# Moving five loads of a graph-attention and expert kernel to ScalarE's DMA queue

**Profile.** The page is one execution under the profiler, slowest core; times in us unless marked ns, Lnnn a source line. Parts: engine busy times, 40 slices in busy tenths (PEclk is TensorE's granted clock), DMA queues, the critical chain, the costliest instruction groups (busy, mean ns, idle before and its releaser), DMA issues.

```text
span 130.4 us, 1815 instructions; the slowest of 8 cores (129.8 to 130.4 us)
## 1 busy us (share of the span) xinstructions
PE 125.2 (96%) x534; PEld 65.8 (50%) x534; DVE 78.7 (60%) x277; ACT 82.1 (63%) x184; POOL 26.3 (20%) x33
## 2 busy tenths in 40 slices
PE   5999998999999999999999999999999999999990
PEld 2655964765754444354466444554454444454530
DVE  1958998897799495779538360079657240172232
ACT  3118775494569797697849784756691852874430
POOL 3035690033030640700330300020300000300030
PEclk9999999999999999999999999999999999999999
DMA  4999400000000000000002000000020000020002
GB/s 101 211 304 317 176 8 0 0 0 0 0 0 5 0 3 0 0 0 0 0 0 85 0 0 0 0 3 0 0 85 0 0 3 0 0 80 0 0 0 80
DMA packets 2041, 4.76 MB, mean 37 GB/s; under 512 B 232, under 2 KB 488, under 8 KB 2032
## 3 DMA queue, kind: packets, MB, share of 16 engines
q1 hardware_dynamic: 2016, 4.64, 11.2%
q10 hardware_dynamic: 16, 0.02, 0.1%
HBM read 3.61 MB, written 1.05 MB: 36 GB/s over the span
## 4 chain that ended last, share of the span: by engine, by line
PE 85%; DVE 9%; ACT 2%; issue 1%; DVEq 0%
PE Y L476 22%; PE Z L467 21%; PE Z L453 6%; PE Z L457 5%; PE Z L454 5%; PE Y L356 4%; ACT scores L501 2%; PE F L396 2%; PE F L391 2%; PE F L432 1%; PE F L371 1%; PE F L403 1%; PE F L379 1%; PE F L375 1%; DVE stat_a L591 1%
## 5 line engine op out<-in xcount | busy, mean ns | idle before, releaser
L467 PE MATMUL Z<-h,e 128*128 128x512 f32 x64 | 32.6, 595 | 0.0
L476 PE MATMUL Y<-h,eo 128*128 128x512 f32 x64 | 31.7, 597 | 0.0
L582 ACT ACTIVATE h_relu<-Z,t_col,s_col 128x512 f32<-128x512 f32 x32 | 24.4, 775 | 8.4 <-PE Z L467 7.1
L575 ACT ACTIVATE h<-Z,t_col,s1u_col 128x512 f32<-128x512 f32 x32 | 24.3, 774 | 6.7 <-PE Z L457 6.7
L778 DVE TENSOR_TENSOR h<-h_relu,route 128x512 f32<-128x512 f32 x32 | 21.5, 700 | 10.4 <-ACT h_relu L582 6.5
L467 PEld LDWEIGHTS Z<-h,e 128*128 128x128 f32 x64 | 11.8, 190 | 8.6 <-issue 6.2
L476 PEld LDWEIGHTS Y<-h,eo 128*128 128x128 f32 x64 | 11.5, 190 | 9.0 <-issue 6.6
L356 PE MATMUL Y<-steady 128*128 128x512 bf16 x39 | 11.5, 442 | 1.4 <-DVE steady L761 1.4
L821 POOL TENSOR_TENSOR residual<-residual,y_bias 128x512 f32<-128x512 f32 x4 | 5.1, 1266 | 36.0 <-ACT residual L537 36.0
L453 PE MATMUL Z<-x_hi,e_hi 128*128 128x512 f16 x32 | 12.2, 382 | 0.0
L454 PE MATMUL Z<-x_hi,e_lo 128*128 128x512 f16 x32 | 12.1, 379 | 0.0
(11 more groups left out here) (159 smaller groups left out, 181.4 us busy)
## 6 DMA issues: line engine op xcount, KB each, us to landing
tok_in<-in_tok_dram SPq DMA_DIRECT2D x3, 384.0 KB, 10.3
out_dram<-out_sb SPq DMA_DIRECT2D x4, 256.0 KB, 2.0
e1t<-in_e1t_dram SPq DMA_DIRECT2D x1, 512.0 KB, 7.8
e<-in_e_dram SPq DMA_DIRECT2D x1, 512.0 KB, 9.0
eo<-in_eo_dram SPq DMA_DIRECT2D x1, 512.0 KB, 10.8
packed<-in_pack_dram SPq DMA_DIRECT2D x1, 265.0 KB, 4.6
tok_in<-in_tok_dram SPq DMA_DIRECT2D x1, 256.0 KB, 3.0
packed<-in_pack_dram SPq DMA_DIRECT2D x1, 168.5 KB, 2.5
```

Of the source, the lines that this page charges most:

```text
L467: pe.matmul(Z2[:, i % 2, :], e2[:, e, :], h1[d][:, :], start=True, stop=True).then_inc(s.z2_done, 1)
L476: pe.matmul(Y[:, :], eo[:, e, :], h2[d][:, :], start=(e == 0), stop=(e == NE - 1)).then_inc(s.y_done, 1)
L575: act.activation(h1[d][:, :], Z1[:, i % 2, :], ACT.Relu, bias=t_col[:, 0, e:e + 1], scale=s1u_col[:, e:e + 1]).then_inc(s.h1_ready, 1)
L582: act.activation(h2_relu[i % RELU_DEPTH][:, :], Z2[:, i % 2, :], ACT.Relu, bias=t_col[:, 1, e:e + 1], scale=s_col[:, 1, e:e + 1]).then_inc ...
```

**Old kernel.**

| what | before |
|---|---|
| time, median of 3 runs | 132.16 us (132.08 to 136.38) |
| the profiled execution's own time | 132.2 us |
| its span (slowest core) | 130.4 us |
| span of the 8 cores | 129.8 to 130.4 us |
| TensorE busy | 125.2 us, 96% |
| ScalarE busy | 82.1 us, 63% |
| VectorE busy | 78.7 us, 60% |
| GpSimd busy | 26.3 us, 20% |
| read from HBM, written | 3.61 MB, 1.05 MB |

**Computes.**

```python
x = x + gnn(layernorm(x), adj)     # attention inside chunks of 64 positions
x = x + ffn(layernorm(x))          # 8 experts, three layers each
# gnn
Wh = h @ W
e = leaky(Wh @ a, 0.2)
scores = softmax(blocks * e, axis=-1)        # blocks: the 64 x 64 diagonal blocks of adj
out = scores @ Wh
y = leaky(out @ W1 + b1, 0.01)
y = leaky(y @ W2 + b2, 0.01)
z = y @ W3 + b3 + out
z = layernorm(z) * ln_g + ln_b
# ffn
w = softmax(mean(x, axis=0) @ Wr + br)       # one weight for each position and expert
h = relu(bn(x @ W1[e] + b1))
h = relu(bn(h @ W2[e] + b2))
y = sum over e of w[e] * (h @ Wo[e] + bo[e])
```

**Patch.** Four loads leave the sync engine's queue for ScalarE's: x of group 0 and the second part of the packed weights go ahead of rows there, the second and third expert layers' weights (e2, eo) behind it. The first `leaky1` stage of ScalarE gets a wait for the packed weights.

```diff
         @block.sync
         def _(sp):
             sp.dma_start(packed[:, 0:PACK_FIRST], pack[:, 0:PACK_FIRST]).then_inc(s.w_landed, 16)
-            sp.dma_start(tok_in[0][:, 0:GB * P], tok[0][:, 0:GB * P]).then_inc(s.x0_landed, 16)
             sp.dma_start(tok_in[0][:, GB * P:], tok[0][:, GB * P:]).then_inc(s.tok0_landed, 16)
-            sp.dma_start(packed[:, PACK_FIRST:], pack[:, PACK_FIRST:]).then_inc(s.pack_landed, 16)
             sp.dma_start(tok_in[1][:, :], tok[1]).then_inc(s.tok1_landed, 16)
             sp.dma_start(flat(e1t), e1t_in).then_inc(s.e1_landed, 16)
-            sp.dma_start(flat(e2), e2_in).then_inc(s.e2_landed, 16)
             sp.dma_start(tok_in[2][:, :], tok[2]).then_inc(s.tok2_landed, 16)
-            sp.dma_start(flat(eo), eo_in).then_inc(s.eo_landed, 16)
             sp.dma_start(tok_in[3][:, :], tok[3]).then_inc(s.tok3_landed, 16)
...
         @block.scalar
         def _(act):
+            act.dma_start(tok_in[0][:, 0:GB * P], tok[0][:, 0:GB * P]).then_inc(s.x0_landed, 16)
+            act.dma_start(packed[:, PACK_FIRST:], pack[:, PACK_FIRST:]).then_inc(s.pack_landed, 16)
             act.dma_start(rows_sb[:, :], rows).then_inc(s.rows_landed, 16)
+            act.dma_start(flat(e2), e2_in).then_inc(s.e2_landed, 16)
+            act.dma_start(flat(eo), eo_in).then_inc(s.eo_landed, 16)
...
                 if name == "leaky1":
+                    if i == 0:
+                        act.wait_ge(s.pack_landed, 16)
                     act.wait_ge(s.mlp1_done, g + 1)
```

**Estimate beforehand.** TensorE, busy 96% of the span, was taken as the bound, its steady work starting after the first groups' score chain. A 2.1 us shift plus 0.3 us made 132.16 + 2.4 = 134.6 us, range 132.9 to 136.5.

**Outcome.** Change in run time: +6.4%.

| what | before | after |
|---|---|---|
| median | 132.12 us (131.86 to 136.38, 4 runs) | 140.44 us (139.94 to 141.17, 4 runs) |
| ratio to before | | 1.064, 95% interval 1.058 to 1.071 |
| the profiled execution's own time | 132.2 us | 139.94 us |
| span of the slowest core | 130.4 us | 138.1 us |
| span of the 8 cores | 129.8 to 130.4 us | 132.9 to 138.1 us |

The change makes the kernel 8.3 us slower. Medians here are over all executions; a ratio can leave out those in which one die's cores ran at a lower clock, or which took over 1.5% more than the shortest of their kernel, so that a ratio and two medians need not agree. Five loads stand in ScalarE's queue after the change: four were moved there, and rows was there before.

A forecast was written before the change was run, and what follows sets the result against it.

The forecast's parts named there:

- That the time would get worse, through rows: ScalarE's queue: rows, third behind x of group 0 and small weights, delay VectorE's bias split; slower, close to the 2% line.
- When rows land: Kernel start, ScalarE's queue: rows, third behind 256 KB and 265 KB, land at 6.2 to 8 us, likely 6.8.
- From the split to the first weighing: VectorE's split to GpSimd's power end: 4.4 us, from 6.8 to 11.2; first weighing was at 9.15, shift 2.1 us after slack.
- TensorE's wait and shared bandwidth, 0.3 us: Added to the start's shift: 0.3 us for TensorE's wait and for later loads sharing bandwidth.
- Bandwidth: Later loads sharing bandwidth: priced within the 0.3 us that also covers TensorE's wait.
- The way to the other side: ScalarE's queue gets a fair share, rows land by 5 us, slack absorbs nearly all, time 132.5 us; no separate chance given.

**Why the prediction was wrong.**

**Main cause.** The kernel became slower because the 16 KB load rows was put behind 521 KB of other loads in ScalarE's queue, and VectorE's list has a stage that reads it (the split of a bias) ahead of the first group's statistics. With that load made late alone, in the kernel before and with all loads in one queue, the kernel took 140.6 us, against 140.4 for the full change and 132.2 before. The lateness costs twice. First, it delays the scores of group 0, by 3 to 5 us on cores that keep their clock (spans of 132.9, 133.9 and 135.4 us after the change, 129.8 to 130.4 before). Second, it leaves TensorE idle in a stretch that warm-up matmuls had filled before, for 2.6 to 4.1 us on five of the eight cores. On these five the granted clock then fell to 0.50 (1.2 GHz), for up to 13.5 us, and that cost up to 5.2 us more. On the slowest core the two are 2.9 and 5.2 us. The time is that of the slowest of eight cores.

**That the time would get worse, through rows.** Right. The prediction held that rows, third in ScalarE's queue, would hold up the bias split and with it everything behind it in VectorE's in-order list. With only that stage moved behind the first weighing, and all loads as in the change, the kernel took 134.4 to 137.0 us in four executions, against 140.4; with the change and rows issued first it took 135.0 to 137.4.

**When rows land.** The prediction said 6.2 to 8 us, likely 6.8, from the landing of one load on one core before. The bias split, which waited for them, began between 7.1 and 9.6 us over the eight cores, at 7.09 on the slowest. The likely value was 0.3 us too early for that core, and two cores, at 8.8 and 9.6 us, lay well outside.

**From the split to the first weighing.** The prediction took 4.4 us from the split to the end of GpSimd's power, and 0.7 us of slack behind it. The 4.4 us were right (7.09 to 11.50 on the slowest core). The slack came from another core: on this one it had been 0.4 us. So the first weighing shifted by 2.9 us, from 8.75 to 11.63, where 2.1 us was forecast.

**TensorE's wait and shared bandwidth, 0.3 us: the step that failed.** The prediction added 0.3 us for TensorE's wait and for later loads sharing bandwidth, with no row behind it. TensorE's wait alone cost 5.2 us on the slowest core, by comparison with another core of the same execution whose bias split began at the same time and whose clock held (first expert layer at 42.95 against 37.75 us). The same stretch of matmuls, from the transposition of probabilities to the small network's second layer, took 13.9 us on the slowest core, where it had taken 7.7 before; on the core whose clock held it took 7.6 both times. The prediction counted idle time of TensorE as time that passes, and not as something after which its clock falls. The Trainium skill, in "TensorE: Matmul & The Clock Gate", section "What's actually happening", says that the gate of TensorE's clock follows how busy the engine has been and passes half of the pulses when it is idle. The trace agrees on the fall: the granted clock of the slowest core was 0.50 from 15.4 us on, right behind 2.98 us without a matmul. It stayed there until 28.9 us, although TensorE had no idle time in that stretch.

**Bandwidth.** The same term held the price of shared bandwidth. With only the second part of the small weights and the later layers' weights moved to ScalarE's queue, and rows and x of group 0 where they had been, the kernel took 136.2 us, ratio 1.031 (1.028 to 1.034): x of group 0 then took 3.5 to 6.0 us to land, against 2.9 to 3.3. The prediction said of the queues only that the loads share the transfer engines, and used that for rows and not for the loads that stayed. The Trainium skill, in "DMA: Bandwidth & Descriptors", section "Issuing engines are not separate DMA queues", says that transfers begun by different engines run on the same 16 DMA engines and interleave there. These landing times agree. In the changed kernel this second cost doesn't show in the total, since late rows alone already gave as much; that the wait for rows hides it is likely and was not measured. It shows once rows are put right: with rows first, or with the bias split moved, no execution took less than 134.4 us.

**The way to the other side.** It said that rows could land by 5 us and the time be 132.5 us. The bias split did start by 4.6 us with rows issued first, and the time was 135.0 to 137.4 us. So this case was mispriced too, for want of the loads that the second queue makes late and of TensorE's slow start, which lasted longer on three of eight cores.

**Left open.** Warm-up matmuls added to fill the idle stretch brought 140.4 to 139.2 us with the changed loads, and 140.6 to 139.3 us with rows late in one queue. They kept the clock on some cores only. So the split of the loss into 3 to 5 us of delay and up to 5 us of clock rests on comparing cores within an execution, and not on a kernel in which the clock held on all eight. Over one profiled execution each of the four kernels in which group 0's scores wait for late rows, the change among them, the granted clock fell on all 15 cores on which TensorE had been idle for 2.2 us or more there. It fell on two of the 17 with 1.8 us or less, and what decided on those two wasn't settled. Nor was it settled which of the loads in the second queue makes the others late.

**What to carry to other kernels.**

Moving a load to another queue also moves whatever stands behind it there: look up who reads the small load that becomes the last in line, and what follows that reader in its engine's in-order list. Moving bulk loads to a second queue also lets them start earlier: with three weight loads moved, two of them, of 512 KB, were issued at 1.7 and 2.2 us in place of 3.6 and 4.9 (on one core), and the load that the start waits for landed later. So it is worth trying to hold such loads back until the urgent ones have landed; that was not run here. Where the start is bound by latency, price a wait of TensorE by what its clock does afterwards, and take the slowest core rather than one core's sum.

**What was not expected of the hardware.**

After 2.98 us without a matmul, TensorE's granted clock was 0.50 for 13.5 us of unbroken work (core 2 of the changed kernel, 15.4 to 28.9 us). With rows late in one queue and more warm-up, one core's clock fell after only 1.06 us of idle time while another's held after 1.49 us.

At the start of a kernel, matmuls can run at half speed with a granted clock of 1.00 in the record. With rows issued first, eight warm-up matmuls took 3.29 us on core 0 and 1.89 us on core 2. The row of core 0 for that stretch is

```profile
5.00:13.40 8.40, 7.69 (x28) 1.00 0.95 295
```

so this cost, 3.3 us by the second transposition, has to be read from the matmuls' durations and not from the clock column. On core 0 it followed 0.71 us of idle time at about 6 us, but another core of the same execution was idle for 0.86 us there and reached full speed early. A slow start that lasts longer also moves the warm-up later: in the changed kernel it left TensorE no idle time on core 7 and 1.33 us on core 3, and these two kept their clock.
